# Gated linear attention on two batches per step with 64-token chunks, and a feed-forward in chunks of 128, in a six-layer decoder kernel

## The chip, the cores and the metric

The kernel runs on one core of a Trainium2 chip: TensorE (PE) with its weight loads (PEld), VectorE (DVE), ScalarE (ACT), GpSimd (POOL), and SyncE (SP), which here only issues DMAs. The metric is the device time of one execution in microseconds. Three runs of the kernel before took 2345.61 to 2353.78 us, with a median of 2347.36. All arithmetic that the text speaks of is fp32 unless it says otherwise.

## The reference, cut to what matters

Six blocks follow each other on x of shape (4, 256, 256), each with a residual and a layer norm: attention, cross-attention with a top-k mask, a mixture of experts, the linear attention, a second cross-attention, a second mixture of experts. The change touches the fourth, with 32 heads, key width 48 and value width 96:

```python
def step(S, inp):
    qt, kt, vt, gt, bt = inp
    S = S * jnp.exp(gt)[..., None, None]
    mem = jnp.einsum('bhk,bhkv->bhv', kt, S)
    delta = (vt - mem) * bt[..., None]
    S = S + jnp.einsum('bhk,bhv->bhkv', kt, delta)
    o = jnp.einsum('bhk,bhkv->bhv', qt * scale, S)
    return (S, o)
...
h = rmsnorm(x, rms1_w)
q = short_conv(h @ Wq, conv_q_w).reshape(b, t, H, DK)
k = short_conv(h @ Wk, conv_k_w).reshape(b, t, H, DK)
v = short_conv(h @ Wv, conv_v_w).reshape(b, t, H, DV)
q, k = (l2norm(q), l2norm(k))
g = -jnp.exp(A_log) * jax.nn.softplus(h @ Wa + dt_bias)
beta = jax.nn.sigmoid(h @ Wb)
o = gated_delta_rule(q, k, v, g, beta)
gate = (h @ Wg).reshape(b, t, H, DV)
o = rmsnorm(o, gnorm_w) * jax.nn.silu(gate)
o = o.reshape(b, t, VD) @ Wo
h2 = x + o
ff = rmsnorm(h2, rms2_w)
out = h2 + jax.nn.silu(ff @ W1) * (ff @ W3) @ W2
```

## The kernel before

It is written for bare engines: each engine has its own program, executed in the written order, and semaphores tie them together (`wait_ge` before, `then_inc` after an instruction). There is no scheduler; the order of each engine around the change is written out by hand in `gdn_pe`, `gdn_act`, `gdn_dve`, `gdn_pool` and `gdn_stream` (SP's loads).

The linear attention takes the recurrence in blocks. Inside a block the deltas solve a triangular system, so the kernel inverts a unit lower-triangular matrix per head and block; between blocks a state of 48x96 per head is carried. Before, a block is 128 tokens, a batch has two of them, and one iteration of the loop handles one batch and a group of four heads: 8 groups x 4 batches = 32 iterations, then two more steps that empty the pipeline (lines 1297 to 1300). An iteration interleaves three stages of three different iterations:

- *front*: the projections of k, q, v (line 1061 and 1070, 256 columns each), their short convolution (ScalarE writes the projection and its last tap, lines 1349 and 1350, VectorE adds three taps, line 1579), SiLU, the decays (GpSimd spreads g, line 1487, TensorE sums it, line 1128, ScalarE takes the exponential, line 1393), the products KK and QK (line 1120) and the masked matrices from them (lines 1672, 1689).
- *back*: the inverse. Four levels double the inverted blocks from 2 to 32 inside the 32x32 diagonal blocks: `level_y` (line 1091), a mask on VectorE (1588), `level_z` (1103), a subtraction (1595) and a 32x32-wise transpose (1599). Then 32 to 64 (lines 1209 to 1228), 64 to 128 (1237, 1249), the deltas of the first block (1259), the state (1270), its products with k and q (1279), the deltas of the second (1286) and the outputs (1293).
- *outp*: the gated norm (1604 to 1635), a transpose (1152) and the product with Wo (1141), which VectorE adds to `res` (1657).

Ahead of the loop x is normalised (`rms_act`, line 942, `rms_dve`, `rms_pe`) after `transpose_x_pe` and `store_xT_act` have already stored the plain transpose of x, as in every layer; then the tables of g and beta, and GpSimd clears buffers (lines 1457 to 1463). Behind it the feed-forward runs in eight chunks of 88 hidden columns: 16 groups up (line 1310), then 8 x 8 products down (line 1316). The weights of the last layer's experts are cast by GpSimd after the first layer (line 2166).

Of the kernel before, what the change touches and what calls it, by code (L numbers as in the profile page):

```python
# [27 lines left out]
class Steps:  # L28
# [9 lines left out]
    def wait(self, alone=False):  # L38
        self.eng.wait_ge(self.sem, self.base + self.k)
        if alone:  # L40
            self.eng.sem_inc(self.passed, 1)
# [10 lines left out]
def build(nc, A, out, stages=6, start=0):  # L52
    ctx = ExitStack()
    with ctx:
# [6 lines left out]
        ARENA = 26 * 1024  # L61
# [15 lines left out]
        bank = [ctx.enter_context(nc.psum_tensor(f"bank{i}", [P, 512], F32)) for i in range(8)]  # L77
# [63 lines left out]
        def store_xT_act(act, layer):  # L141
            n = 0
            for half in range(2):
                for c in range(DC):
                    n += 1
                    act.wait_ge(xT_blocks, 4 * layer + n)
                    act.activation(x_T[:, c, half * 512:(half + 1) * 512], bank[4 + 2 * c + half][:, :],
                                   ACT.Copy).then_inc(xT_ready, 1)
# [660 lines left out]
        HG = 4  # L809
        NG = H // HG  # L810
        KP = 64
        GV = HG * DV
        VC = GV // P
        PAD = 3
        CS = 4
        U = ST * HG
        BLK = 32
        FF, FC = 704, 8
        FP = FF // FC
        g3_wk = sb("g3_wk", [P, DC, HG, KP])  # L820
        g3_wq = sb("g3_wq", [P, DC, HG, KP])
        g3_wv = sb("g3_wv", [P, DC, GV])
        g3_wg = sb("g3_wg", [P, DC, GV])
        g3_wo = sb("g3_wo", [P, VC, D])
        g3_ab = sb("g3_ab", [P, DC, 2 * H])
# [3 lines left out]
        g3_ck = sb("g3_ck", [P, 2, H // 2, CS])  # L829
        g3_cv = sb("g3_cv", [P, H * DV // P, CS])  # L830
        below = sb("below", [P, P])
        upto = sb("upto", [P, P])
        lower = sb("lower", [P, P])
        minus_pairs = sb("minus_pairs", [P, BLK])
        ident_blk = sb("ident_blk", [P, BLK])
        quadrant = sb("quadrant", [P, 4, BLK])
# [4 lines left out]
        g3_sqx = wk("g3_sqx", [P, D])  # L841
        tabs = wk("tabs", [P, 4, NT, H])
        g3_t1 = wk("g3_t1", [P, NT, H])
        g3_t2 = wk("g3_t2", [P, NT, H])
        loop_at = arena_at[0]
        hb = wk("hb", [P, DC, S])
        tb = wk("tb", [P, 4, ST, HG])
        cwb = wk("cwb", [P, 2 + 2 + VC, CS])
        xk, xq = (wk(n, [P, 2, PAD + S]) for n in ("xk", "xq"))
        xv = wk("xv", [P, VC, PAD + S])  # L850
        yk, yq = (wk(n, [P, 2, S]) for n in ("yk", "yq"))
        yv = wk("yv", [P, VC, S])
        kS, qS = (wk(n, [P, 2, S]) for n in ("kS", "qS"))
        kM = wk("kM", [P, HG, S])
        vS = wk("vS", [P, VC, S])
        gM = wk("gM", [P, ST, HG, P])
        Dx = wk("Dx", [P, ST, HG, P])
        Dm = gM
        Am = wk("Am", [P, U, P])
        Pm = wk("Pm", [P, ST, HG, P])  # L860
        PT = wk("PT", [P, ST, HG, P])
        sq = wk("sq", [P, ST, 2 * HG, KP])
        ss = wk("ss", [P, ST, 2 * HG])
        rn = wk("rn", [P, ST, 2 * HG])
        rb = wk("rb", [P, ST, HG])
        cc = wk("cc", [P, ST, HG])
        cg = wk("cg", [P, HG])
        kdM = wk("kdM", [P, HG, P])
        kdN = wk("kdN", [P, HG, P])
        kq2 = wk("kq2", [P, 2, 2, P])  # L870
        rqb = wk("rqb", [P, ST, HG])
        gam = wk("gam", [P, HG])
        R = wk("R", [P, ST, HG, DV])
        KSs = wk("KSs", [P, HG, DV])
        T_c, TT_c = (wk(n, [P, U, BLK]) for n in ("T_c", "TT_c"))
        Yc = wk("Yc", [P, U, BLK // 2])
        Y2 = wk("Y2", [P, U, BLK])
        T64 = wk("T64", [64, U, 64])
        Y3 = wk("Y3", [64, U, 64])
        TTf = wk("TTf", [P, U, P])  # L880
        dl = wk("dl", [P, ST, HG, DV])
        S1 = wk("S1", [P, HG, DV])
        X = wk("X", [P, ST, HG, DV])
        sx = dl
        ms = wk("ms", [P, U])
        gt = wk("gt", [P, ST, GV])
# [1578 lines left out]
```

## Time and profile before

| what | value |
|---|---|
| median of three runs | 2347.36 us |
| the profiled execution | 2346.24 us, of which the span of instructions is 2344.5 us |
| TensorE, VectorE, ScalarE, GpSimd busy | 83%, 57%, 44%, 24% of the span |
| loop of the linear attention | from 496.88 us to 1951.2 us |
| mean granted TensorE clock | 0.912 |

The profile shows one execution. Times are from the start of the span. A TensorE row gives the start of the first and the end of the last of its matmuls; an fp32 product counts there as two matmul instructions (passes). "Granted clock" is the share of full TensorE speed in a stretch. The chain that ended last follows, from the last instruction back, what released each step.

### The profile page before, as it was taken

The page shows a single profiled execution, that of the slowest core. Times are in us where ns is not written, and L with a number is a line of the kernel's source. Part 1 is how long each engine was busy: PE and PEld are TensorE (multiplying, and loading weights), DVE is VectorE, ACT ScalarE, POOL GpSimd, SP SyncE. Part 2 cuts the span into 40 slices and gives each one's busy share as a digit, 9 for nine tenths or more (in the row PEclk, how much of TensorE's full clock was granted, in tenths as well). Part 3 has the DMA queues.
Part 4 walks back from the last instruction along what each step waited for, and adds up shares of the span by engine and source line. Part 5 has one row for each costly group of instructions (what it writes and reads, how often), then busy time and mean ns, then how long its engine had stood idle before and what let it go on. Part 6 is the DMA issues. An engine that isn't in the chain of part 4 may idle for free.

```text
span 2344.5 us, 72614 instructions
## 1 busy us (share of the span) xinstructions
PE 1937.1 (83%) x29760; PEld 1445.6 (62%) x29760; DVE 1326.3 (57%) x3271; ACT 1026.6 (44%) x2064; POOL 551.4 (24%) x776
## 2 busy tenths in 40 slices
PE   6998219769889989889889889899898887988874
PEld 4665115457777777777677677677677763555532
DVE  2654674445765666666756756756656632144368
ACT  3345102344554554554554554544545523133345
POOL 3100100023323333333333233233233220010023
PEclk9999558969999999999999999999999977999798
DMA  3000201100000000000000000000000001000000
GB/s 71 1 2 16 59 0 34 47 2 0 0 20 7 0 20 7 4 17 7 11 10 7 20 0 7 20 0 7 20 0 7 0 2 37 0 1 1 1 0 18
DMA packets 50311, 28.22 MB, mean 12 GB/s; under 512 B 27166, under 2 KB 49486, under 8 KB 50254
## 3 DMA queue, kind: packets, MB, share of 16 engines
q1 hardware_dynamic: 50254, 27.43, 4.4%
q8 instruction: 40, 0.66, 0.1%
q14 instruction: 17, 0.14, 0.0%
HBM read 26.37 MB, written 1.05 MB: 12 GB/s over the span
## 4 chain that ended last, share of the span: by engine, by line
PE 54%; DVE 23%; issue 12%; ACT 10%; POOL 1%; DMA 0%; DVEq 0%; ACTq 0%; POOLq 0%; SPq 0%
DVE arena L1579 8%; PE bank L1141 4%; PE bank L1120 3%; PE bank L1061 3%; PE bank L1293 3%; PE bank L290 2%; PE bank L743 2%; PE bank L1078 2%; PE bank L1310 2%; PE bank L340 2%; ACT L1323 2%; PE bank L1259 2%; PE bank L1270 2%; PE bank L1109 2%; PE bank L1286 2%
## 5 line engine op out<-in xcount | busy, mean ns | idle before, releaser
L1579 DVE SCALAR_TENSOR_TENSOR arena<-arena 128x256 f32<-128x256 f32 x672 | 329.9, 539 | 5.7
L1498 POOL TENSOR_TENSOR arena<-arena,quadrant 128x1024 f32<-128x1024 f32 x33 | 66.1, 2004 | 592.8 <-DVE arena L1599 592.8
L1120 PE MATMUL bank<-arena 128*128 128x128 f32 x1024 | 149.0, 290 | 18.3 <-ACT arena L1393 18.3
L1091 PEld LDWEIGHTS bank<-arena 32*32 32x32 f32 x8448 | 85.9, 106 | 125.3 <-issue 125.2
L1091 PE MATMUL bank<-arena 32*32 32x16 f32 x8448 | 97.0, 181 | 65.1 <-DVE arena L1599 62.5
L1349 ACT ACTIVATE arena<-bank 128x256 f32<-128x256 f32 x224 | 88.6, 395 | 136.5 <-PE bank L1070 69.3
L1120 PEld LDWEIGHTS bank<-arena 128*128 128x128 f32 x1024 | 126.9, 195 | 24.5 <-ACT arena L1393 21.4
L1440 ACT ACTIVATE arena<-bank 128x384 f32<-128x384 f32 x99 | 48.7, 492 | 197.8 <-PE bank L1286 115.7
L1657 DVE TENSOR_TENSOR res<-res,bank 128x512 f32 (+1 forms) x34 | 23.4, 688 | 178.1 <-PE bank L1141 178.1
L475 DVE TENSOR_REDUCE arena<-bank 128x2 f32<-128x512 f32 x128 | 80.8, 686 | 68.1 <-PE bank L290 68.0
L1078 PE MATMUL bank<-g_wg,arena 128*128 128x384 f32 x256 | 117.7, 591 | 0.0
L1678 DVE TENSOR_TENSOR arena<-bank,arena 128x384 f32<-128x384 f32 x33 | 18.4, 558 | 164.7 <-PE bank L1279 164.7
L1141 PE MATMUL bank<-g_wo,arena 128*128 128x256 f32 x408 | 110.0, 408 | 1.1 <-ACT arena L1402 1.1
L1518 POOL TENSOR_TENSOR arena<-arena,minus_pairs 32x256 f32<-32x256 f32 x128 | 81.6, 638 | 121.5 <-DVE arena L1672 115.9
L1350 ACT ACTIVATE arena<-bank,arena 128x256 f32<-128x256 f32 x224 | 110.1, 492 | 0.0
L1103 PEld LDWEIGHTS bank<-arena 32*32 32x32 f32 x8448 | 87.7, 109 | 33.0 <-issue 29.4
L1103 PE MATMUL bank<-arena 32*32 32x16 f32 x8448 | 99.8, 183 | 3.9 <-DVE arena L1588 2.3
L1070 PE MATMUL bank<-x_T,g_wv 128*128 x384 | 100.0, 396 | 0.0
L406 ACT ACTIVATE arena<-bank 128x512 f32<-128x512 f32 x128 | 67.6, 598 | 58.7 <-PE bank L328 58.7
L2300 POOL TENSOR_TENSOR res<-res,arena 128x512 f32<-128x512 f32 x32 | 37.4, 1168 | 228.0 <-DVE arena L2288 228.0
L328 PE MATMUL bank<-arena 32*128 32x256 f32 x512 | 87.9, 410 | 0.0
L1323 ACT ACT_TABLE_LOAD x66 | 84.7, 1283 | 2.0
(362 smaller groups left out, 4620.4 us busy)
## 6 DMA issues: line engine op xcount, KB each, us to landing
g_wv<-in_g_wv SPq DMA_DIRECT2D x8, 384.0 KB, 3.5
g_wg<-in_g_wg SPq DMA_DIRECT2D x8, 384.0 KB, 4.0
g_wo<-in_g_wo SPq DMA_DIRECT2D x8, 384.0 KB, 3.2
arena<-in_f_w SPq DMA_DIRECT2D x3, 704.0 KB
m_wi<-in_m_wi SPq DMA_DIRECT2D x16, 128.0 KB, 2.2
g_wk<-in_g_wk SPq DMA_DIRECT2D x16, 96.0 KB, 2.4
g_wq<-in_g_wq SPq DMA_DIRECT2D x16, 96.0 KB, 2.5
m_stage<-in_m_wgT SPq DMA_DIRECT2D x8, 176.0 KB
```

The lines of the kernel that those rows point to most:

```text
L328: ins = pe.matmul(bank[3 + u % RU][:, tc * S:(tc + 1) * S], a0_km[r, HC * c + hl, b * S + tc * P:b * S + (tc + 1) * P], a0_qm[r, x % 2, :] ...
L1070: ins = pe.matmul(bank[6 + m // 2][:, (m % 2) * S:(m % 2 + 1) * S], g3_wv[:, c, m * P:(m + 1) * P], h_T[:, c, bass.ds(b * S, S)], start=(c ...
L1078: ins = pe.matmul(bank[4 + st][:, 0:GV], hb[:, c, st * P:(st + 1) * P], g3_wg[:, c, :], start=(c == 0), stop=(c == DC - 1))
L1091: ins = pe.matmul(bank[0][r, u * 16:(u + 1) * 16].rearrange("p (b s) -> p b s", s=s), Am[r, u, BLK * q:BLK * q + BLK], TT_c[r, u, :].rearr ...
L1103: ins = pe.matmul(bank[1][r, u * 16:(u + 1) * 16], T_c[r, u, :], Yc[r, u, :], start=True, stop=True)
L1120: ins = pe.matmul(bank[dst + st][:, h * P:(h + 1) * P], src[:, h // 2, st * P:(st + 1) * P], kM[:, h, st * P:(st + 1) * P], start=True, st ...
L1141: ins = pe.matmul(bank[3][:, st * D:(st + 1) * D], oT[:, st, m, :], g3_wo[:, m, :], start=(m == 0), stop=(m == VC - 1))
L1323: act.add_instruction(mybir.InstLoadActFuncSet(name=nc.get_next_instruction_name(), engine=mybir.EngineType.Activation, act_func_set_id=6, ...
L1349: act.activation(x[:, m, PAD:], p, ACT.Copy)
L1350: ins = act.activation(y[:, m, :], p, ACT.Copy, scale=cwb[:, m0 + m, CS - 1:CS])
L1518: ins = pool.tensor_tensor(T_c[r, :, :], Am[r, :, BLK * q:BLK * q + BLK], minus_pairs[r, :].unsqueeze(1).to_broadcast([BLK, U, BLK]), ALU. ...
L1579: ins = dve.scalar_tensor_tensor(y[:, m, :], x[:, m, tap:tap + S], cwb[:, m0 + m, tap:tap + 1], y[:, m, :], ALU.mult, ALU.add)
```

## The change

What it does:

- A block (chunk) is 64 tokens. Two batches lie on the partitions together, batch parity in the upper and lower 64 rows, so one step handles two batches x 4 heads x 4 chunks (U = 16 units): 8 groups x 2 pairs = 16 steps, then two that empty the pipeline. All loops are unrolled.
- Projections of k, q, v take both batches at once (512 columns); weights are stored per group in one load each.
- KK and QK come from one product per unit on 64x64 tiles of the array (`products`). It yields QK already in the orientation in which the output product needs it (`PT`), so `transpose_P` falls away. The 64-to-128 merge of the inverse falls away too.
- The state is carried over four chunks, so there are three state updates and three reads (`from_state`, `outer`) instead of one, on 64x64 tiles, with VectorE forming `R - KS` and the sums between them.
- The L2 norm of q goes into the root-mean-square of the gated norm, that of k into `irk` and `cc`.
- PSUM banks 4 to 7 rotate by a written table, `SLOTS`; `take` makes TensorE wait for the reader of four slots earlier.
- Ahead of the loop, x isn't transposed for this layer, and eight DMAs bring `res` into the new token order; afterwards the second cross-attention's copies and four output DMAs put it back.
- The feed-forward has six chunks of at most 128; W1 and W3 are loaded before the loop, W2 after it.
- The last layer's expert weights are loaded and cast behind the loop (`moe1_cast_pool`, `moe1_stream`), into the arena.

The diff, cut to its core:

```diff
-        HG = 4
+        HG, CK, NC, NB = 4, 64, 4, 2
...
-        FF, FC = 704, 8
-        FP = FF // FC
+        LEVELS = (2, 4, 8, 16)
+        FF = 704
+        FC = -(-FF // P)
...
+        SLOTS = ("L0 0 D0, L1 0 D1, tv0 1 R0, tv1 1 R1, pk0 0 xk0, tv2 1 R2, tv3 1 R3, pk1 0 xk1, pq0 0 xq0, pq1 0 xq1, "
...
+        def take(pe, name, i, k=0):
+            n = slot[name, i] + k
+            if n >= 4:
+                after(pe, *held[n - 4])
+            return bank_of(name, i, k)
...
+                def project(name, blk):
...
+                    p = take(pe, name, i)
                     for c in range(DC):
+                        ins = pe.matmul(p[:, :], g3_kqv[:, c, blk * P:(blk + 1) * P],
+                                        h_T[:, c, i % 2 * 512:(i % 2 + 1) * 512]
+                                        .rearrange("p (c b t) -> p b c t", c=NC, b=NB), start=(c == 0), stop=(c == DC - 1))
...
+                def deltas(c):
...
+                    for h in range(HG):
+                        for b in range(NB):
+                            r = slice(CK * b, CK * b + CK)
+                            ins = pe.matmul(bank[2][r, h * DV:(h + 1) * DV], TTf[r, c * HG + h, :], R[r, c * HG + h, :],
+                                            start=True, stop=True)
...
+                def from_state(c):
+                    after(pe, f"Sa{c - 1}" if c > 1 else "S0", j)
...
+                def products(x):
+                    after(pe, "siluq", i)
+                    p = [take(pe, f"kk{x}", i, hh) for hh in range(2)]
...
+                    after(act, "yk1", i)
+                    after(act, "e3", i - 2)
+                    silu("siluk", lambda m: kq[i % 2][:, m, :, 0, :, :], yk, 2)
+                if back:
+                    after(act, "Y", j)
...
+                    after(pool, "gs3", j)
+                    pool.tensor_tensor(gt[:, :, :], gt[:, :, :], g3_gn[:, :].unsqueeze(1).to_broadcast([P, U, DV]),
+                                       ALU.mult).then_inc(G["gtw"], 1)
+                if front:
+                    after(pool, "A1", i)
+                    after(pool, "kdc", i)
+                    after(pool, "gtw", j)
...
+                if n != GDN_AT:
+                    transpose_x_pe(pe, n)
+                    pe.wait_ge(xT_ready, 4 * (n + 1 - (n > GDN_AT)))
```

The order on the engines, at the three places that the prediction speaks of. `x16` counts products here, of two passes each; "ISA" and "REGISTER_ALU" are bookkeeping.

TensorE before, from the merge of 32 to 64 to the deltas, in the last third of an iteration (`g_wo` is Wo, line 1120 is KK):

```order
L1209 MATMUL bank<-arena 32x32 x16
L1141 MATMUL bank<-g_wo,arena 128x256 x3
L1054 ISA
L1221 MATMUL bank<-arena 32x32 x16
L1228 MATMUL bank<-arena 32x32 x8
L1141 MATMUL bank<-g_wo,arena 128x256 x3
L1054 REGISTER_ALU
L1237 MATMUL bank<-arena 64x64 x8
L1054 REGISTER_ALU x2
L1120 MATMUL bank<-arena 128x128 x4
```

TensorE now, the same stretch of a full step: Y (line 1126), the last projection of v, Z (1135), transposed keys (1197), deltas (1150), transposed outputs (1227), outer products (1164), inner outputs (1177), state reads (1188):

```order
L1126 MATMUL ps<-arena 32x32 x32
L1078 MATMUL ps<-x_T,g_kqv 128x512 x2
L1135 MATMUL ps<-arena 32x32 x32
L1197 MATMUL ps<-ident,arena 128x128 x4
L1150 MATMUL ps<-arena 64x96 x8
L1197 MATMUL ps<-ident,arena 128x128 x4
L1227 MATMUL ps<-ident,arena 128x128 x3
L1164 MATMUL ps<-arena 64x96 x8
L1227 MATMUL ps<-ident,arena 128x128 x3
L1177 MATMUL ps<-arena 64x96 x8
L1188 MATMUL ps<-arena 64x96 x16
L1227 MATMUL ps<-ident,arena 128x128 x6
```

The merge has two groups instead of five, and it stands between projections instead of outputs and KK.

ScalarE now, in the same stretch: copies and last taps of the projections of v (lines 1383, 1384), SiLU of k (1388), Y2 (1471), TTf (1477), d0 (1395), the first state (1483), SiLU of q:

```order
L1383 ACTIVATE arena<-ps 128x2x256
L1384 ACTIVATE arena<-ps,g_cw 128x512
L1388 ACT_TABLE_LOAD
L1388 ACTIVATE arena<-arena 128x2x4x64 x2
L1471 ACTIVATE arena<-ps 32x512 x2
L1477 ACTIVATE arena<-ps 32x16x32 x2
L1395 ACTIVATE arena<-ps 128x384
L1483 ACTIVATE arena<-ps 128x384
L1388 ACTIVATE arena<-arena 128x2x4x64 x2
L1408 ACTIVATE arena<-ps 128x384
```

Before, the copies of the merge (lines 1409, 1421) stood behind the exponentials and squares of the front, not behind a projection of the same step.

VectorE now, at the end of a step: the third tap of v (line 1651), the last state read (1708 to 1712), the matrices A and PT from KK and QK (1734), the norm of q, an output, the last X, V (1849):

```order
L1651 SCALAR_TENSOR_TENSOR arena<-arena,g_cw 128x512 x3
L1708 TENSOR_TENSOR arena<-ps,arena 128x2x2x96
L1711 TENSOR_TENSOR arena<-arena 128x384
L1712 TENSOR_TENSOR arena<-ps,arena 128x2x2x96
L1734 TENSOR_TENSOR arena<-ps,arena 128x4x64 x8
L1839 TENSOR_REDUCE arena<-arena 128x16
L1841 TENSOR_SCALAR arena<-arena 128x16
L1756 TENSOR_TENSOR res<-res,ps 128x512
L1727 TENSOR_TENSOR arena<-arena,ps 128x384
L1849 STREAM_TRANSPOSE arena<-arena 128x512
```

Before, A (line 1672) stood ahead of the state's reads (1678); now it stands behind the last of them.

## Rows read from the trace of the kernel before

**Rows 1.** The page, part 1: engines, busy us (share of the span) and instructions.
```profile
PE 1937.1 (83%) x29760; PEld 1445.6 (62%) x29760; DVE 1326.3 (57%) x3271; ACT 1026.6 (44%) x2064; POOL 551.4 (24%) x776
```

**Rows 2.** Chain that ended last, in order of time: start us, us, what.
```profile
496.88 3.79 PE bank L1061 x8
...
542.20 1.79 PE bank L1293 x16
...
1849.13 1.79 PE bank L1293 x16
...
1946.28 4.23 PE bank L1141 x12
...
1962.68 56.89 PE bank L1310 x128
...
2021.02 27.91 PE bank L1316 x128
```

**Rows 3.** Windows: stretch, its us, busy us per engine (instructions), granted clock, DMA.
```profile
1238.92:1282.86 43.94, 39.42 (x786) 31.71 (x786) 27.72 (x68) 22.70 (x47) 13.96 (x19) 0.96 0.04 9
1251.70:1255.00 3.30, 3.30 (x70) 2.13 (x71) 3.23 (x9) 2.00 (x5) 0.00 (x0) 0.66 0.00 0
1902.00:1915.00 13.00, 10.02 (x413) 8.97 (x413) 3.95 (x10) 1.96 (x4) 0.99 (x2) 0.50 0.02 4
```

**Rows 4.** TensorE in order of time, one iteration of the loop: start us, us, line.
```profile
1240.54 1.92 PE L1061 MATMUL bank<-x_T,g_wk 128*128 x8
...
1251.70 0.72 PE L1091 MATMUL bank<-arena 32*32 32x16 f32 x64 [1.93 <-DVE arena L1599]
...
1259.64 1.09 PE L1135 MATMUL bank<-ident,arena 128*128 128x128 f32 x8
...
1267.44 0.69 PE L1209 MATMUL bank<-arena 32*32 32x32 f32 x32 [0.79 <-DVE arena L1599]
...
1268.07 1.56 PE L1141 MATMUL bank<-g_wo,arena 128*128 128x256 f32 x6
...
1272.08 1.14 PE L1237 MATMUL bank<-arena 64*64 64x64 f32 x16
```

**Rows 5.** The same view in layer 0, scores on 32-row groups and outputs on 32-column tiles.
```profile
101.10 0.37 PE L290 MATMUL bank<-arena 32*128 32x256 f32 x1
101.11 0.37 PE L328 MATMUL bank<-arena 32*128 32x256 f32 x1
...
102.82 1.08 PE L340 MATMUL bank<-arena 128*32 128x256 f32 x12
```

**Rows 6.** VectorE in order of time, the same iteration.
```profile
1257.87 2.55 DVE L1579 SCALAR_TENSOR_TENSOR arena<-arena 128x256 f32<-128x256 f32 x6
...
1281.11 0.56 DVE L1681 TENSOR_TENSOR arena<-arena 128x384 f32<-128x384 f32 x1
```

**Rows 7.** ScalarE in order of time, the same iteration.
```profile
1250.57 1.28 ACT L1370 ACT_TABLE_LOAD   x1
...
1262.61 1.08 ACT L1393 ACTIVATE arena<-bank 128x512 f32<-128x512 f32 x2
```

**Rows 8.** GpSimd in order of time, the same iteration.
```profile
1247.14 1.62 POOL L1492 TENSOR_TENSOR arena<-arena,g_gn 128x768 f32<-128x768 f32 x1 [1.27 <-DVE arena L1610]
...
1276.01 2.73 POOL L1518 TENSOR_TENSOR arena<-arena,minus_pairs 32x256 f32<-32x256 f32 x4 [3.50 <-DVE arena L1672]
```

**Rows 9.** VectorE, ScalarE and GpSimd in order of time, ahead of the loop.
```profile
457.69 2.67 DVE L122 TENSOR_SCALAR x_tok<-res,mv,rstd 128x256 f32<-128x256 f32 x8
...
462.82 0.42 ACT L942 ACTIVATE arena<-x_tok 128x256 f32<-128x256 f32 x1
...
487.64 0.18 POOL L1457 MEMSET arena<- 128x6 f32 x3 [231.08 <-ACT arena L1338]
...
489.56 6.99 POOL L1463 MEMSET arena<- 128x1024 f32 x14
```

**Rows 10.** Groups by line, the MoE weights: busy, mean ns, idle before, releaser.
```profile
L2166 POOL CAST m_gu<-m_stage 128x704 f32 x8 | 6.3, 790 | 15.3 <-DMA m_staged<-in_m_wdT 15.3
```

More of the change, by code:

```diff
@@ L36, in done, with wait @@
         self.k += 1
-    def wait(self, alone=False):
-        self.eng.wait_ge(self.sem, self.base + self.k)
+    def wait(self, alone=False, behind=0):
+        self.eng.wait_ge(self.sem, self.base + self.k - behind)
         if alone:
@@ new lines, in inner @@
+                def inner(c):
+                    after(pe, f"dl{c}", j)
+                    if c:
+                        after(pe, f"X{c - 1}", j)
+                    else:
+                        after(pe, "X3", j - 1)
+                    for h in range(HG):
+                        for b in range(NB):
+                            r = slice(CK * b, CK * b + CK)
+                            ins = pe.matmul(bank[3][r, h * DV:(h + 1) * DV], PT[j % 2][r, c * HG + h, :],
+                                            dl[r, c % 2, h, :], start=True, stop=True)
+                    ins.then_inc(G[f"o{c}"], 1)
@@ new lines, in gdn_pe @@
+                if outp:
+                    outputs_T(0)
+                if back:
+                    outer(0)
+                if outp:
+                    outputs_T(1)
+                if back:
+                    inner(0)
+                    from_state(1)
+                if outp:
+                    outputs_T(2)
+                    outputs_T(3)
+                if back:
+                    deltas(1)
+                    gates(0)
+                    outer(1)
+                    inner(1)
+                    gates(1)
+                    from_state(2)
@@ new lines, in gdn_pe @@
+                if front:
+                    products(0)
+                if back:
+                    deltas(2)
+                    gates(2)
+                    outer(2)
+                    inner(2)
+                if front:
+                    tok_kq("tkq0", 0, 1)
+                if back:
+                    from_state(3)
+                    gates(3)
+                if front:
+                    tok_kq("tkq1", 1, 1)
+                if back:
+                    deltas(3)
+                if front:
+                    products(1)
@@ L1411, in step @@
+                if outp:
+                    evict_oT(2)
+                    evict_oT(3)
+                if back:
+                    after(act, "og1", j - 1)
+                    gate(0)
+                    after(act, "o0", j)
+                    evict("d2", "dl2", dl[:, 0, :, :])
+                    gate(1)
+                    gate(2)
                 if front:
-                    ready("ss")
-                    act.activation(rn[:, :, :], ss[:, :, :], ACT.Ln).then_inc(L["rn_log"], 1)
@@ new lines, in gdn_dve @@
+                    add_state(2)
+                if front:
+                    conv_v((2,))
+                if back:
+                    from_state(3)
+                if front:
+                    for x in range(2):
+                        matrices(x)
+                        triangles(x)
+                    for x in range(2):
+                        after(dve, f"sqq{x}", i)
+                    after(dve, "ms", i - 2)
+                    st_.done(dve.tensor_reduce(ssq[i % 2][:, :], sqq[:, :, :], AX.X, ALU.add))
+                    st_.wait()
+                    dve.tensor_scalar(ssq[i % 2][:, :], ssq[i % 2][:, :], 1e-6, 1e-5 * DK, ALU.add, ALU.mult)\
+                        .then_inc(G["eq"], 1)
```

1367 lines of the change are left out of this document (687 added, 680 removed), and 16 rows, old and new, of tables (EVENTS, LOOP_SEMS, SLOTS).

## Prediction

> **What bounds the kernel now.** I read four views, in this order. The page's first part [rows 1]: TensorE (PE) is busy 83% of the span, VectorE (DVE) 57%, ScalarE (ACT) 44%, GpSimd (POOL) 24%. The chain that ended last, in order of time [rows 2], says where the span goes: the linear attention's loop begins at 496.88 us and its last output matmuls end at 1950.51; the addition behind them ends at 1951.2. So 1454 of the 2344.5 us are this loop, and the feed-forward behind it takes 56.89 + 27.91 us of TensorE alone. Between the end of the first iteration's last matmuls (542.20) and the same of the 31st (1849.13) lie 30 iterations: 43.6 us each, 87.1 us for two. The windows [rows 3] show what one is made of: TensorE 39.4 of 43.9 us, VectorE 27.7, ScalarE 22.7, GpSimd 14.0. TensorE is the bound, with 4.5 us of waits and a little lost clock (0.96 granted, where 1 is the upper of its two levels, 2.4 GHz, and 0.5 the lower, 1.2). So the question is what TensorE has to do per step of two batches, and how long it waits for the others inside such a step.
>
> **Prices.** An fp32 product runs as two passes. 128 passes of 512 columns take 56.89 us [rows 2]: 0.444 each, 0.87 ns per column; 256 columns cost half (8 in 1.92, the last one's drain included [rows 4]), so wide projections save nothing per column. A 128-column transpose costs 0.136, a 256-column output pass 0.25 (6 in 1.56), 64 passes on 32x32 tiles 0.70, 32 passes of 32 columns on two such tiles 0.69. A 64x64 tile alone takes 1.14 for 16 passes of 64 columns: 0.056 for the columns and about 0.012 on top. So 96 columns cost 0.095 and 128 columns 0.123 per pass and tile [rows 4].
>
> Whether the four 64x64 tiles run side by side no row shows directly; the nearest are in layer 0 [rows 5]. Matmuls on different 32-row groups begin 10 ns apart though each lasts 0.37, and 12 passes of 256 columns on three 32-column tiles take 1.08 where one after the other they would need 2.67. I take all tiles of a 64x64 group as concurrent; the other end is one at a time. The Trainium skill, "TensorE: Matmul & The Clock Gate", Part 3, says that matmuls start and end strictly in program order; by that, a tile's second pass would hold up the next tile, and at most two tiles would overlap. The trace disagrees: lines 290 and 328 issue four passes per row group in a row, yet one pass of each begins in turn. By that rule the sum below would be 5.4 us longer.
>
> **The change on TensorE, per step of two batches** (passes x price). Projections 28 x 0.444 = 12.4; gates 16 of 384 columns 5.3; decay exponents 4 x 0.444 = 1.8 (before, 8 for the same work: 3.6); levels 8 x 128 passes 11.2, as before; 40 transposes 5.5 (before 56: the probabilities are no longer transposed); outputs 24 x 0.25 = 6.0; the last block level, two groups of 64 passes, 2.8 (before five groups an iteration, some 7.7 in two, since the 64-to-128 merge falls away); KK and QK in one go, 32 passes over four tiles, 2 x 0.98 = 2.0 (before 64 passes of 128 columns and new weights, by the transposes' 0.136, 8.7); deltas and inner outputs 8 x 8 x 0.095 = 6.1; outer products 3 x 4 x 0.095 = 1.1; reads of the state 3 x 8 x 0.095 = 2.3. **Sum 56.5 us**, 62 with two tiles at a time, 79 with one. Two iterations of before hold 78.8.
>
> **The waits inside the step.** The chain from the first level (y0) to the next step's, each engine in its written order. Y and Z are the last block level; d, s, o, e with a chunk's number are deltas, outer products, inner outputs and state reads; g gates, tkq the transposed q, oT transposed outputs, kk the KK and QK product. Times count from y0:
> - Levels, value transposes, seven projections and Y fill TensorE to 26.8; VectorE's mask, subtraction and 128x512 transpose (0.42 + 0.42 + 0.71 by 1.05 ns per element from [rows 6]) lie beneath them.
> - Then Z waits for Y2, and ScalarE has in front of it the last projection's two copies (1.1), a table load of 1.28, and k's two SiLUs (1.1); with Y2's own two copies (1.1) [rows 7] Z starts at 31.4. TensorE idles 4.6.
> - Z, TTf's copies, d0, its copy, s0, S0: 36.2. ScalarE then does q's SiLUs, keys, X0, keys (3.5), and oT3 waits for the bank that the last frees: 39.7. d1, g0, s1, o1, g1, e2, kk0 to 46.5.
> - VectorE reaches state read 2 at 46.6 behind the norm of k; d2, g2, s2, o2, tkq0, the state's addition, e3: 53.1.
> - VectorE's third tap of v (three of 0.69) sits before state read 3; behind that (1.7) come A0 and PT0 (four of 0.42), and the gate g3 needs the bank that PT0 frees: 57.9. Idle 4.8. Then g3, tkq1, d3, kk1: 61.6.
> - GpSimd weights the last gate (1536 wide, twice row L1492's 1.62) and builds the next W, four pieces of 32x512 (1.2 each, from 2.73 for four of 256) and one addition of 1.0 [rows 8]: 70.3; VectorE's transpose: 71. TensorE's outputs and next exponents end at 70.2, so the two meet.
>
> So 71 us, 15 of them idle on TensorE. The clock comes on top: behind a wait of 1.93 [rows 4] the granted clock was 0.66 over the next 3.3 us [rows 3], which loses 0.34 x 3.3 = 1.1. For two waits of nearly 5 us a step I estimate 1.5 each: 3. **A step: 74 us against 87.1.** VectorE (some 43 a step), ScalarE (some 29) and GpSimd (24) stay below that.
>
> **The sum.** Steps 2 to 15 are full: 14 x 74 = 1036. Step 0 has no back half (36: seven pairs of copies, three taps each, A, W in a row), step 1 no outputs (70), step 16 only level and state (50: its 32x32 levels stand with nothing between, as behind 1902 us), step 17 only outputs (17). Loop 1209 against 1454.3: **-245**.
> - Ahead of the loop: layer 3 no longer transposes x, so the squares begin when the first of x's eight tiles is written (about 458.1) instead of at 462.82 [rows 9]: -4.7. GpSimd's clearing of 7.0 us (and 1.9 before it) goes; four small matmuls, two exponentials and one decay product (2.0) come: -5.6. The eight transfers that move x and the copy of it (2048 wide, 4.3 by row L1492 of [rows 8]) lie beside the projections of a and b. Bounds: 0 if they land late, -11.
> - Feed-forward: 12 groups of 8 passes instead of 16, six chunks down instead of eight: a quarter of 56.89 + 27.91, **-21.2**. Its third weight matrix lands under the norm's 11 us, as all three do now.
> - The MoE weights come behind the loop instead of early. Casts and their waits were 6.3 + 15.3 and the same again at most for the second matrix [rows 10]; about 64 us of feed-forward cover them. Uncovered they would cost some 30. Four output transfers instead of one: +1.
>
> -245 - 10 - 21 + 1 = -275. The profiled execution took 2346.24 us (span 2344.5), 1.1 below the median of the runs shown, 2347.36; so **2070 us**.
>
> **Rivals.**
> - *Forecast, a step of 70 to 79* (2014 to 2140): 0.57.
> - *Tiles queue, or the clock stays low behind d0, a step of 84.* Two tiles at a time add 5.4; the 20 us of TensorE work between d0 and kk1 at half clock would add 20, of which the idle time absorbs half. 14 x 10 and 12 at the edges: about 2220. For it: every product of the state now hangs between two copies. Against it: the iteration before, with its own waits, holds 0.96 on average [rows 3]. 0.24. The Trainium skill's strict order, named above, would lead here.
> - *The waits overlap better, a step of 64*: Z's and g3's waits shrink because ScalarE runs ahead of my order. 14 x 10 and 15: about 1915. Against it: both stand in written order. 0.15.
> - *Slower: half clock throughout.* In the emptying loop, 1902 to 1915 us, TensorE was busy 10.0 of 13 us on just such short matmuls with waits between, and was granted 0.50 [rows 3]. With 56.5 doubled and 8 of waiting a step takes 121, the loop some 1970, the kernel about 2830. It decides from a step of 92, where 56.5/c + 15 reaches 92: a mean clock c of 0.73 in the steady steps. Against it: the loop before has 0.96 with the same 32x32 levels, and projections still stand between them. 0.04.
>
> A change of 0.3% is what a measurement of this kernel can tell. All but the last rival are faster: faster 0.95, same 0.01, slower 0.04. From 1965 to 2200 holds eight in ten: it leaves out most of the third case and the upper half of the second.
>
> **What would show it.** TensorE's products of 64x64: deltas near 0.8 us a group, KK and QK near 1.0. The step from one last outer line to the next near 74 us, TensorE busy 57 to 62 of it at 0.9 or more; two idle stretches over 3 us, one ended by ScalarE's Y2 copies, one by VectorE's PT0. Feed-forward near 42.7 and 20.9. Wrong would be a step ended by GpSimd alone, 64x64 groups above 1.2 us, a clock under 0.8, or waits of TensorE that no engine ends.

## The result and the profile after

Four runs of the changed kernel took 2259.25 to 2269.05 us, median 2260.61; the kernel before, run beside it, has a median of 2346.49 (2344.23 to 2353.78, four runs). The ratio is 0.9636 with a 95% interval of 0.9605 to 0.9668. The change is faster, by 86 us and not by the 276 forecast; 2261 lies outside the range, 1965 to 2200. The profiled execution took 2269.05 us, with a span of 2267.3.

The page's first part, the clock granted in its 40 slices, and the queue that brings instructions (packets, MB, share), which answer to [rows 1]:

```profile
PE 1710.5 (75%) x29484; PEld 1119.9 (49%) x29484; DVE 1157.3 (51%) x2245; ACT 751.7 (33%) x1397; POOL 493.8 (22%) x420
...
PEclk9999557977788888888888887888888778899897
...
q8 instruction: 230, 3.77, 0.7%
```

TensorE's share fell from 83% to 75%, though it is still the busiest, and its clock in the loop stands at 7 to 8 tenths. The loop runs from 479.03 to the end of the last output matmuls at 1882.33: 1403.3 us, where 1209 were forecast and 1454 had been needed. From one step's first outer product (line 1164) to the next takes 85.3 us on average over the fourteen full steps (567.81 to 1762.61), where the forecast said 74. The windows (length, busy us of PE, PEld, DVE, ACT, POOL with their instructions, granted clock, DMA share, GB/s) show all full steps, and of one step the stretch from its first level to Y, to be held against [rows 3]:

```profile
597.36:1798.30 1200.94, 937.89 (x22402) 631.91 (x22400) 646.60 (x1013) 407.85 (x762) 357.81 (x213) 0.84 0.04 11
1115.26:1148.45 33.19, 30.27 (x1060) 18.18 (x1061) 15.67 (x26) 6.75 (x13) 7.14 (x5) 0.74 0.02 4
```

The first window holds the full steps from the start of one step's front to the next, 85.8 us each. 937.89 / 14 is 67.0 us of TensorE a step, where 56.5 at the upper clock were summed, and 18.8 us are idle, where 15 were expected. So both parts are too large. TensorE in order of time (start, us, line) shows where, in the step of which the second window is a part:

```profile
1115.26 1.26 PE L1099 MATMUL ps<-arena 32*32 32x16 f32 x128 [1.45 <-DVE arena L1849]
...
1117.26 0.87 PE L1110 MATMUL ps<-arena 32*32 32x16 f32 x66
1119.15 1.04 PE L1110 MATMUL ps<-arena 32*32 32x16 f32 x62 [1.03 <-issue]
1120.13 3.78 PE L1078 MATMUL ps<-x_T,g_kqv 128*128 128x512 f32 x4
...
1126.08 0.64 PE L1110 MATMUL ps<-arena 32*32 32x16 f32 x54
1128.31 1.19 PE L1110 MATMUL ps<-arena 32*32 32x16 f32 x74 [1.58 <-issue]
...
1143.03 1.98 PE L1078 MATMUL ps<-x_T,g_kqv 128*128 128x512 f32 x4
...
1156.93 1.92 PE L1135 MATMUL ps<-arena 32*32 32x32 f32 x64 [4.94 <-ACT arena L1471]
...
1174.19 1.05 PE L1209 MATMUL ps<-arena 64*64 64x128 f32 x32
1176.88 0.89 PE L1150 MATMUL ps<-arena 64*64 64x96 f32 x16 [1.63 <-DVE arena L1711]
...
1186.94 2.90 PE L1219 MATMUL ps<-g_wg,x_T 128*128 128x384 f32 x4 [4.04 <-DVE arena L1734]
```

Four things can be read here. Z (line 1135) waits 4.94 us for ScalarE's Y2 copies and the last gate (line 1219) 4.04 us for VectorE's PT0: these two waits were forecast, at 4.6 and 4.8. The products on 64x64 tiles cost what was forecast (deltas 0.89, KK and QK 1.05, forecast 0.8 and 1.0); KK and QK lie on all four tiles, and two at a time would have taken 2.0 by the forecast's price, so the four do run side by side. But a group of level products stops in its middle for more than a microsecond, twice, with "issue" as the reason: no engine ends that wait. And the same four passes of a projection take 3.78 us at 1120.13 and 1.98 at 1143.03; at 1120.13 the granted clock is 0.50 (1120 to 1124 us).

TensorE's waits over the full steps (us in total, times, longest), by what ended them:

```profile
PE ps L1135 <- ACT arena L1471: 69.2, 14, 4.9
PE ps L1219 <- DVE arena L1734: 56.5, 14, 4.0
PE ps L1110 <- issue: 38.6, 42, 2.0
...
PE ps L1150 <- DVE arena L1711: 22.8, 14, 1.7
...
PE ps L1099 <- issue: 7.7, 16, 0.8
```

3.3 us a step are waits inside the level groups that end with "issue". What else differs there is the code itself. The next lines are the DMA view of the kernel before, 1000 to 1800 us, which is all loop, and then of the changed kernel in the stretch of levels above (packets, MB, share of 16 engines):

```profile
DMA packets 12654, 6.72 MB, mean 8 GB/s; under 512 B 8664, under 2 KB 12654, under 8 KB 12654
...
q1 hardware_dynamic: 12654, 6.72, 3.2%
```

```profile
q8 instruction: 8, 0.13, 1.7%
```

All packets of the first are on the data queue: in 800 us of its loop the kernel before loads no instruction at all; the unrolled kernel loads eight pieces of 16 KB in these 33 us. That gave the two theories. **Supply**: unrolled, TensorE's code comes in too slowly for the level groups, which are 128 passes and 128 weight loads in little more than a microsecond. **Clock**: each wait leaves TensorE at half clock behind it, for longer than the forecast's 1.5 us of loss. The rival of both is the **chain**: ScalarE, VectorE and GpSimd set the step, and TensorE would only wait elsewhere.

### The profile page after: what moved, and what is told of

It reads as the page before. It is cut to its first block and busy times, and to the rows that moved or that the text cites. A ratio compares the mean times of both kernels' runs of the same rounds, so it can differ in the third digit from the quotient of the medians.

```text
span 2267.3 us, 66053 instructions
## 1 busy us (share of the span) xinstructions
PE 1710.5 (75%) x29484; PEld 1119.9 (49%) x29484; DVE 1157.3 (51%) x2245; ACT 751.7 (33%) x1397; POOL 493.8 (22%) x420
## 3 DMA queue, kind: packets, MB, share of 16 engines
HBM read 27.44 MB, written 1.05 MB: 13 GB/s over the span
## 5 line engine op out<-in xcount | busy, mean ns | idle before, releaser
L1651 DVE SCALAR_TENSOR_TENSOR arena<-arena,g_cw 128x512 f32<-128x512 f32 x336 | 287.6, 910 | 12.8 <-ACT arena L1384 12.8
L1078 PE MATMUL ps<-x_T,g_kqv 128*128 128x512 f32 x448 | 268.8, 733 | 2.5 <-issue 2.5
L1219 PE MATMUL ps<-g_wg,x_T 128*128 128x384 f32 x256 | 119.8, 598 | 60.5 <-DVE arena L1734 60.5
L1099 PEld LDWEIGHTS ps<-arena 32*32 32x32 f32 x8192 | 88.0, 117 | 113.6 <-DVE arena L1849 46.5
L1110 PE MATMUL ps<-arena 32*32 32x16 f32 x8192 | 103.5, 189 | 45.0 <-issue 43.7
L1110 PEld LDWEIGHTS ps<-arena 32*32 32x32 f32 x8192 | 92.1, 118 | 81.6 <-issue 80.3
L1099 PE MATMUL ps<-arena 32*32 32x16 f32 x8192 | 96.5, 188 | 46.3 <-DVE arena L1849 33.2
L1078 PEld LDWEIGHTS ps<-x_T,g_kqv 128*128 128x128 f32 x448 | 90.1, 222 | 78.3 <-issue 75.0
L480 DVE TENSOR_REDUCE arena<-ps 128x2 f32<-128x512 f32 x128 | 80.8, 686 | 68.4 <-PE ps L295 68.3
L1150 PE MATMUL ps<-arena 64*64 64x96 f32 x1024 | 73.1, 296 | 32.4 <-DVE arena L1711 27.5
L1238 PE MATMUL ps<-g_wo,arena 128*128 128x256 f32 x384 | 92.7, 392 | 3.3 <-ACT arena L1399 2.6
L333 PE MATMUL ps<-arena 32*128 32x256 f32 x512 | 88.0, 411 | 0.0
```

Of the source, the lines that this page charges most:

```text
L333: ins = pe.matmul(bank[3 + u % RU][:, tc * S:(tc + 1) * S], a0_km[r, HC * c + hl, b * S + tc * P:b * S + (tc + 1) * P], a0_qm[r, x % 2, :] ...
L480: dve.tensor_reduce(a0_qtok[:, b * ST:(b + 1) * ST, c * P + g * GR + HC * DH + hl], bank[u % RU][:, :].rearrange("p (a n) -> p a n", a=ST) ...
L1078: ins = pe.matmul(p[:, :], g3_kqv[:, c, blk * P:(blk + 1) * P], h_T[:, c, i % 2 * 512:(i % 2 + 1) * 512] .rearrange("p (c b t) -> p b c t" ...
L1099: ins = pe.matmul(bank[0][r, u * 16:(u + 1) * 16].rearrange("p (b s) -> p b s", s=half), Am[r, u, q % 2 * BLK:(q % 2 + 1) * BLK], V_c[r, u ...
L1110: ins = pe.matmul(bank[1][r, u * 16:(u + 1) * 16], W_c[r, u, :], Yc[r, u, :], start=True, stop=True)
L1150: ins = pe.matmul(bank[2][r, h * DV:(h + 1) * DV], TTf[r, c * HG + h, :], R[r, c * HG + h, :], start=True, stop=True)
```

## The experiments

Each run's kernel time, its step (mean of fourteen, from one first outer product to the next), and the stretch from the first level to the start of Y (mean of the fourteen full steps), the last two from the trace of its profiled execution. The time is the median of four executions for the change, reorder2 and reorder2_fill, and one execution for the others; the four of the change lie within 10 us. The three versions with "pairs" in their name leave out the weights of every odd unit in the level groups.

| run | us | step | first level to Y |
|---|---|---|---|
| the change | 2260.6 | 85.3 | 31.6 |
| fill | 2190.3 | 79.6 | 30.3 |
| y2_early | 2202.8 | 81.2 | 31.0 |
| pt0_early | 2154.1 | 78.3 | 30.4 |
| pairs | 2060.9 | 72.6 | 19.5 |
| split | 2251.1 | 84.2 | 30.6 |
| pairs_padded | 2245.1 | 84.1 | 30.9 |
| y2_pt0 | 2112.9 | 76.0 | 31.4 |
| y2_pt0_gates | 2127.5 | 76.6 | 31.4 |
| reorder | 2106.2 | 74.4 | 32.4 |
| reorder2 | 2067.0 | 72.5 | 32.3 |
| pairs_fill | 2008.9 | 68.6 | 19.5 |
| reorder2_fill | 2069.9 | 73.0 | 32.2 |
| strip | 2282.1 | - | - |

The last column is the main finding: 30 to 32 us on average in every version that issues all the instructions, in whatever order and at whatever clock (single steps lie between 28 and 35), and 19.5 where the level groups have half of them. In y2_pt0_gates and the three versions named reorder it holds one gate more.

### Work in place of the waits

```diff
+def fill(n, name, i_):
+    after(pe, name, i_)
+    for _ in range(n):
+        pe.matmul(bank[2][:, :], below[:, :], h_T[:, 0, 0:512], start=True, stop=True)
...
+fill(1, "dl3", j - 1)      # level_y(0)
+fill(6, "dl3", j - 1)      # last_z
+fill(4, "dl2", j)          # gates(3)
```

> Nothing is taken away: 11 products of 512 columns (0.89 us each at the upper clock, some 9.8 us a step) are added on TensorE, 1 ahead of the first level, 6 ahead of Z, 4 ahead of the last gate, into a free bank, so that TensorE works while it would wait. Clock theory (the waits put TensorE at half clock for 7 to 10 us behind each, and that is what the step of 85.8 us has over the forecast's 74): the clock of the steady steps rises from 0.84 to above 0.92, the Z group falls from 1.92 to about 1.3 and the last gate from 2.90 to about 1.6, and in spite of the added work the step falls to 77 to 82, the kernel from 2261 to 2140 to 2200. Rival, the step is set by the chain through ScalarE, VectorE and GpSimd: clock up, time unchanged within 15 us (longer waits instead). Rival, instruction supply alone holds the clock down: clock stays at 0.82 to 0.86 and the kernel is slower, 2265 to 2330.

Windows and TensorE in order of time, of the run fill:

```profile
643.00:1678.00 1035.00, 911.47 (x21091) 580.70 (x21090) 599.59 (x936) 376.24 (x703) 326.84 (x194) 0.96 0.04 13
1082.01:1110.35 28.34, 25.01 (x1061) 15.80 (x1061) 15.66 (x26) 6.76 (x13) 7.13 (x5) 0.94 0.02 5
```

```profile
1085.64 0.94 PE L1115 MATMUL ps<-arena 32*32 32x16 f32 x90 [1.13 <-issue]
...
1119.18 1.20 PE L1141 MATMUL ps<-arena 32*32 32x32 f32 x64
```

Nothing is taken away, some 10 us of work is added to each step, and the kernel is 70 us faster. The clock rises from 0.84 to 0.96, Z takes 1.20 instead of 1.92. So the half clock behind the waits is real: without it the step is 5.7 us shorter. But the waits on "issue" stay at the upper clock too, 3.3 us a step inside the level groups as before, and the stretch of levels gives up only 1.3 of its 31.6 us: the clock is not what makes it long.

### One wait taken away at a time

The order on ScalarE, in short:

```diff
 xv0, xv1
+Y2 copies (2)
 xv2
 siluk
-Y2 copies (2)
```

> ScalarE's two Y2 copies go ahead of the last projection's copies, the table load and k's SiLUs. Z then starts when the last projection ends (0 instead of 4.9 us of wait); the first transpose of k waits for the SiLUs instead, some 2.3 us, and d0 comes 3.3 us earlier. Chain alone: 14 steps by 3.3, about 2215. Clock theory on top: the half-clock stretch behind Z shrinks from 10 us to 3 to 7, worth another 2 to 4 a step: 2160 to 2190. If only the order of ScalarE behind it counts (TTf, d0 late by as much): 2255 to 2265.

VectorE's calls, in short:

```diff
 from_state(2)
+matrices(0); triangles(0)
 conv_v((1,)); add_output(2); add_state(2); conv_v((2,)); from_state(3)
-matrices(0); triangles(0)
 matrices(1); triangles(1)
```

> VectorE makes A0 and PT0 (four products of 0.42) ahead of v's second tap instead of behind the third and state read 3, so that the bank for the last gate is free some 5 us earlier. The 4.0 us wait of the last gate goes. Chain alone: at most 14 x 4, about 2205, less where state read 3 or the third tap is now later. Clock theory: the 6.8 us of half clock behind that wait go as well, another 3 a step: 2160 to 2175. If GpSimd's end of the step (last gate's weighting, W, V) sets the time: 2245 to 2265, with a longer wait of the first level.

TensorE in order of time, first of y2_early, then of pt0_early:

```profile
1122.46 1.20 PE L1135 MATMUL ps<-arena 32*32 32x32 f32 x64
1126.26 1.12 PE L1197 MATMUL ps<-ident,arena 128*128 128x128 f32 x4 [2.60 <-ACT arena L1388]
1127.33 1.54 PE L1150 MATMUL ps<-arena 64*64 64x96 f32 x16
```

```profile
1125.42 1.56 PE L1219 MATMUL ps<-g_wg,x_T 128*128 128x384 f32 x4
```

With Y2 early, Z no longer waits, and the transposes of k wait 2.60 us for the SiLUs instead, as worked out; the deltas behind still run at half clock (1.54 for the 0.89 of above). The step falls by 4.1, little more than the chain's 3.3, and the kernel's 2202.8 lies between the two ranges expected: of 2 to 4 us of clock a step, 0.8 came. With PT0 early the gate does not wait and takes 1.56 instead of 2.90; the step falls by 7.0, the wait of 4.0 and 3.0 more. The half clock behind that wait can account for them: in the changed kernel the 9.06 us from 1186.94 to 1196 were granted 0.68, which by estimate loses 0.32 x 9.06 = 2.9. The kernel's 2154.1 us are 6 below the range. Together (y2_pt0, below) they are worth 9.3 of the sum's 11.1.

### Half the instructions, and the same number again

```diff
-for u in range(U):
+for u in range(0, U, 2):
...
-    ins = pe.matmul(bank[1][r, u * 16:(u + 1) * 16], W_c[r, u, :], Yc[r, u, :], ...)
+    ins = pe.matmul(bank[1][r, u * 16:(u + 2) * 16], W_c[r, u, :], Yc[r, u:u + 2, :], ...)
```

> Each level group has 64 products of 32 columns instead of 128 of 16: the same columns, half the instructions, with the weights of the even head of each pair, so the inverse is wrong. The group's own time is expected between 0.8 and 1.3 us at the upper clock, as the 64 products of 32 columns of Y take 1.2 now. If the idle stretches inside z groups (2.8 us a step, and 0.6 inside y groups) come from the supply of instructions: they fall below 0.5 a step, the half clock that follows the second one goes too, and the step falls by 3.4 + some 4, to 77 to 79, the kernel to 2140 to 2170. If they come from something else in the group (banks, tiles, data): they stay at 2 or more a step and the kernel stays above 2225.

Behind each such group the run pairs_padded puts empty passes:

```diff
+for u in range(0, U, 2):
+    for q in range(4):
+        r = slice(BLK * q, BLK * q + BLK)
+        pe.matmul(bank[2][r, 0:2], minus_pairs[r, :], ident_blk[r, 0:2], start=True, stop=True)
```

> The level groups of the run with pairs (64 passes of 32 columns; the inverse is wrong), and behind each 64 empty passes of 2 columns into a free bank: the number of instructions of the changed kernel, almost without their work. Supply of instructions: the idle inside the level groups comes back, the stretch from the first level to Y takes 30 us or more again (19.3 with pairs, 33.2 in the changed kernel), step 83 to 87, kernel 2235 to 2275. Only the work of the passes counts: 8 groups by at most 0.7, step 72.6 to 78, kernel 2060 to 2145, no idle inside the groups.

TensorE in order of time in the run pairs, then TensorE's waits of pairs_padded between 700 and 1600 us (10.7 steps; line 1094 is the empty passes, 1118 the z groups):

```profile
1102.22 0.75 PE L1099 MATMUL ps<-arena 32*32 32x32 f32 x64 [1.33 <-DVE arena L1849]
...
1103.71 0.75 PE L1110 MATMUL ps<-arena 32*32 32x32 f32 x64
1104.39 1.99 PE L1078 MATMUL ps<-x_T,g_kqv 128*128 128x512 f32 x4
```

```profile
PE ps L1094 <- issue: 15.6, 17, 1.7
...
PE ps L1118 <- issue: 12.8, 18, 1.4
```

With half the instructions a group takes 0.75 us, the waits on "issue" all but vanish (one of 1.4 us between 700 and 1500 us), the projections run at the upper clock, and the stretch takes 19.5 us. The kernel gained far more than expected: 12.7 us a step, where 7.4 were put on supply. With empty passes of two columns in place of the other half, 30.9 us are back, the step returns to 84.1 and the waits to some 2.7 us a step, now in whichever group the code runs out. The number of instructions sets this stretch, not what they compute. Of the 12.7 us between the change and pairs the groups' own work is 8 x (1.26 - 0.75) = 4.1; the other 8.6 are supply, with the half clock that it brings.

### The same instructions, spread

The calls on TensorE, in short:

```diff
-level_z(0); project("pk0", 0)
+project("pk0", 0, 0); level_z(0); project("pk0", 0, 1)
-level_z(1); project("pk1", 1)
+project("pk1", 1, 0); level_z(1); project("pk1", 1, 1)
```

> The two products of pk0 and of pk1 are put apart, one ahead of z0 (z1) and one behind, so that 0.9 us more lies between a y group and its z group; nothing is added or taken away. If TensorE's code comes in at a limited rate (in the stretch of levels of the early-PT0 run about one piece of 16 KB in 3.45 us, 128 passes with their weight loads), the stretch from the first level to Y holds some 8.8 pieces and takes 30 us however its parts are ordered: the idle moves to other groups, the step stays at 83 to 86, the kernel at 2240 to 2265. If the idle belongs to a z group that follows a y group too closely, it goes: 2.8 us and the half clock behind it, step 77 to 81, kernel 2150 to 2200.

TensorE's waits between 700 and 1600 us in split (10.7 steps; line 1100 the y groups, 1111 the z groups):

```profile
PE ps L1100 <- issue: 12.9, 18, 1.3
...
PE ps L1111 <- issue: 10.3, 21, 0.8
```

In the z groups this wait fell from 2.8 to 1.0 us a step, in the y groups it rose from 0.6 to 1.2, and the stretch is still 30.6 us: a rate, not a place. Step 84.2, kernel 2251, as supply has it.

### The rate by itself

```diff
 pe.wait_ge(g3_masks, 1)
+for u in range(128):
+    for q in range(4):
+        r = slice(BLK * q, BLK * q + BLK)
+        pe.matmul(bank[2][r, u % 32 * 16:(u % 32 + 1) * 16], ident_blk[r, :], minus_pairs[r, 0:16], ...)
```

> The disputed cost by itself: ahead of the loop, between layer 3's transposes and the projection of a and b, TensorE gets 512 further products of 16 columns on 32x32 tiles in a row (1024 passes of the kind and price of a level group, into a free bank, no wait between them). By their work: 0.0098 us each at the upper clock (1.26 for 128), 10 us; 0.015 each at the lower (1.91), 15 us. By the supply of code, 128 passes in 3.45 us: some 27 us, 23 where the first pieces have been fetched ahead, with idle stretches that no engine ends; kernel longer by as much.

TensorE in order of time, the strip:

```profile
457.35 2.78 PE L1055 MATMUL ps<-minus_pairs,ident_blk 32*32 32x16 f32 x256 [0.88 <-ACT x_T L971]
462.92 1.90 PE L1055 MATMUL ps<-minus_pairs,ident_blk 32*32 32x16 f32 x128 [2.79 <-issue]
466.93 1.90 PE L1055 MATMUL ps<-minus_pairs,ident_blk 32*32 32x16 f32 x128 [2.10 <-issue]
470.38 1.90 PE L1055 MATMUL ps<-minus_pairs,ident_blk 32*32 32x16 f32 x128 [1.55 <-issue]
```

This is the cleanest reading of the study. 256 passes run at 11 ns each, then the strip goes in pieces of 128 passes, 16 KB of code, one every 3.45 us: 27 ns a pass, 25.3 us for the 1024 instead of 10 at the upper clock, and the kernel is 21.5 us longer than the change. The clock does not explain it: the pieces were granted 0.50 (462.90 to 482.60 us), and at that level the work of one is the 1.90 us shown, 15 ns a pass. Now the stretch of levels can be estimated: 8 x 128 level passes, 12 transposes and 24 projection passes are 1060, or 8.3 pieces by 3.45: 28.6 us. The means in the table, 30.3 to 32.4, lie 2 to 4 above that; what the rest of them is was not taken apart. The run fill, at 0.94 of the clock, needs 28.3 in the step shown, one of its shortest.

### Versions that keep all the work

> Both reorderings together, Y2's copies early on ScalarE and A0, PT0 early on VectorE. The two waits lie at different places of the step, each with its own stretch of half clock, so the gains add: 85.3 - 4.1 - 6.9 = 74.3 a step, kernel 2090 to 2115. If the chain at the end of the step (GpSimd's W, VectorE's transpose) or the levels' stretch takes it up: 2120 to 2155.

> The two reorderings, and two of the four gates moved into the stretch of levels (one ahead of y3, one behind Y), the other two to the places of the first two; KK and QK's second half ahead of d3. If the stretch of levels is set by the supply of instructions, the gates' 2.7 us of TensorE with 32 passes cost next to nothing there, and the place that they leave is won: 2.5 to 4 a step on top of the two reorderings, kernel 2035 to 2070. If it is set by TensorE's work or by the other engines: no gain over the two reorderings, 2090 to 2120.

y2_pt0 came out at 2112.9, in its range, its step at 76.0, where 74.3 were expected. In y2_pt0_gates one gate lies in the stretch of levels, and the stretch did not grow (31.4 in both), as supply has it; but the kernel lost 15 us, outside both ranges. TensorE in order of time there:

```profile
1112.78 1.56 PE L1188 MATMUL ps<-arena 64*64 64x96 f32 x32 [5.23 <-DVE arena L1722]
```

State read 3 waits 5.23 us for state 2's addition, which on VectorE stands behind A0, PT0 and v's second tap: what had been hidden by the gates was now on the path. The expectation had not followed VectorE's queue. Mending that order gave reorder, and ScalarE's order on top gave reorder2:

```diff
 matrices(0); triangles(0)
-conv_v((1,)); add_output(2); add_state(2); conv_v((2,)); from_state(3)
-matrices(1); triangles(1)
+add_state(2); add_output(2); from_state(3)
+matrices(1); triangles(1); conv_v((1, 2))
```

> The run with two gates moved, and VectorE's order mended: state 2's addition and state read 3 ahead of v's second and third tap, A1 and PT1 ahead of both as well. The 5.2 us wait of state read 3 goes (back to about 1), and W, which waits for A1, comes earlier. If the stretch of levels is set by the supply of code and has swallowed the two gates: step 75.5 - 4 to 6, 69 to 72, kernel 2035 to 2080. If the chain of chunk to chunk (state read, delta, addition) sets the second half whatever VectorE's order: 74 to 76, kernel 2105 to 2130.

> The same, and on ScalarE the copies of k (keys) and of the first deltas ahead of q's SiLUs, so that the banks for the last two transposed outputs come free some 2 us earlier and d1's copy is not late: 1.5 to 2.5 a step on top of the run before, kernel 2005 to 2060 and about 0.87 to 0.88 of the kernel before. If the second half's chain runs through something else: same as the run before within 10 us.

reorder took 2106.2, 26 us above its range: the first level now waits 3.3 us a step for W. reorder2 took 2067.0 (four runs, 2064.93 to 2070.24), a ratio of 0.8796 to the kernel before (0.8769 to 0.8823), still 7 us above its range. It leaves out nothing and beats both kernels, at a step of 72.5 of which 32.3 are the stretch of levels.

### Both causes at once

> The level groups with half the instructions (pairs; the inverse is wrong) and the eleven filling products ahead of the first level, Z and the last gate. With pairs alone 17 of the 72.6 us of a step run at half clock, behind Z's and the last gate's wait. If the two causes (supply of code, half clock behind waits) are all that the forecast lacked, filling gives back some 6 of the 8.5 us: step 65 to 68, clock 0.97 or more, kernel 1955 to 1995; the forecast's own terms for such a step are 74 less 3 of clock less 5.6 of half as many level passes, 65.4. If the other engines' chain takes up what TensorE gains: step 70 to 73, kernel 2025 to 2065.

> The last reordered version with three filling products (2.7 us at the upper clock) where the first level waits 3.3 us for GpSimd's W and VectorE's transpose; nothing else. Clock theory: the half clock over the first levels and projections (some 10 us behind that wait) goes, 2 to 4 us a step, kernel 2067 to 2010 to 2040. If the supply of code sets the stretch of levels whatever the clock: the same levels wait for code instead, 2055 to 2075.

Windows of pairs_fill, and its longest waits of TensorE between 700 and 1500 us (11.7 steps):

```profile
700.00:1500.00 800.00, 722.26 (x13041) 451.18 (x13035) 538.66 (x846) 334.10 (x624) 298.75 (x178) 1.00 0.04 14
```

```profile
PE ps L1156 <- DVE arena L1719: 19.6, 12, 1.7
PE ps L1233 <- ACT arena L1425: 15.2, 22, 0.7
PE ps L1194 <- DVE arena L1727: 12.1, 12, 1.0
```

With the clock at 1.00 and one wait of 0.5 us on "issue" in all, the step is 68.6, 4.0 below pairs, and 3.2 above the 65.4 that the forecast's terms give: neither the expected 65 to 68 nor the chain's 70 to 73. Of the 3.2, 0.4 are the level groups (8 x 0.75 against 8 x 0.70) and 2.6 the waits above that the forecast's chain did not have (the second delta 1.6, state read 3 1.0). This run also shows TensorE's work by itself: busy 722.26 us less 115.09 of filling products is 52.1 a step, and with the 4.1 that the level groups saved 56.2, against 56.5 summed. In reorder2_fill the filler took the wait and raised the clock, and the kernel took 2069.9 (ratio 0.8809, 0.8774 to 0.8843), the same as reorder2. TensorE's waits in that run, 700 to 1500 us, say why:

```profile
PE ps L1115 <- issue: 31.8, 34, 1.7
```

The same run without the filler had 16.1 us of this wait in 900 us. Where the supply sets the stretch, a better clock turns into more waiting for code.

## Why the prediction was wrong

The direction and the TensorE sum held; **the step that failed is "A step: 74 us against 87.1"**, and in it the first item of the chain, "Levels, value transposes, seven projections and Y fill TensorE to 26.8". By that item Y starts some 23.6 us after the first level (26.8 less one projection and Y). Measured are 31.6: the supply of code, which no term of the sum held, though the prediction itself named "waits of TensorE that no engine ends" as what would make it wrong.

- *The 85.3, by place.* First level to Y: 31.6 against 23.6, +8.0. Y to Z: 8.3 on average against 7.8, +0.5 (1148.45 to 1156.93 in the step shown). Z to the next step's first level: the rest, 45.4 against 42.6 with the forecast's 3 us of clock, +2.8. Together 11.3. The runs agree on the sizes: 8.6 for supply (pairs), 4.0 for the clock behind the waits where 3 were put (pairs to pairs_fill), some 2.6 of waits for the second delta and state read 3, less 8 x 0.14 for level groups that were cheaper as work than priced: 11.1.
- *The prices.* The tiles of 64x64 run four at a time (KK and QK 1.05); the rival of queueing tiles fell. A level group of 128 passes took 1.26 at the upper clock, forecast 1.40. Its price from [rows 4] was right as work and blind as supply: those rows come from a loop that loaded no code in the 800 us shown.
- *The two waits.* 4.9 and 4.0 against 4.6 and 4.8: right in place, cause and size.
- *The clock.* The forecast carried 1.1 us of loss over from the one row of a 1.93 us wait [rows 3] and took 1.5 for a wait of 5. With PT0 early, a wait of 4.0 and 3.0 of clock went together. Of the second rival, a clock that stays low behind the waits was right as a mechanism; its 84 for the step came near the 85.3, but for another reason in the main. The half clock throughout, the slower rival, did not come: 0.84, above its 0.73.
- *The edges of the loop.* Step 1 took 83.5 (forecast 70) and step 16 some 67 (50): they have the levels too. Step 0 34.8 (36), step 17 17 (17).
- *Ahead of the loop* -17.9 against -10.3. The moved squares (-4.6) came as forecast, and GpSimd's clearing and what takes its place nearly so (-6.2 for -5.6); 4.8 us were won before the layer begins, in lines that the change did not touch, and 2.1 by a and b's projection at a better clock.
- *Feed-forward and what follows*, by groups in order of time:

```profile
1895.25 43.62 PE L1340 MATMUL ps<-x_T,arena 128*128 128x512 f32 x96 [0.78 <-ACT x_T L971]
1940.33 23.92 PE L1347 MATMUL ps<-arena 128*128 128x256 f32 x96 [1.46 <-DVE arena L1864]
...
1974.28 14.02 PE L1987 MATMUL ps<-ctx_T,x_wk 64*128 64x512 f32 x16 [0.69 <-ACT x_T L153]
```

43.62 and 23.92 against 42.7 and 20.9. The second is a price taken from the wrong shape: the passes before had 88 rows and took 0.218 each [rows 2], those after have 128, and 0.25 us each is what the output passes of that shape had shown [rows 4]. The next layer's key projection ran at half clock in this execution (14.02, before 7.13). The MoE weights were hidden, as forecast.

The Trainium skill, "Runtime: NRT & Kernel Launch", section "Instruction fetch mechanics", says that code comes in blocks of 16 KB, 256 instructions, fetched while the block before runs, that this is hidden because an engine issues more slowly than the blocks arrive, and that kernels prefer full unrolling. The block size agrees with the strip (128 passes and their loads a piece). That it is hidden does not: 27 ns a pass by supply, 11 to 15 by work.

What stays open: why a piece comes every 3.45 us and not sooner. No run changed that, and none put the changed step back into a loop: that a loop would be free of this rests on the kernel before, which loaded no code.

## What to carry to other kernels

When a loop is unrolled, price its densest stretch twice: by the work, and by the number of instructions at the rate at which code arrives; a price read inside a loop does not hold the second. A stretch that takes the same time in every order and at every clock is set by something that none of these touch, so look at "issue" waits and at the instruction queue. And a wait of TensorE costs more than itself: here a wait of 4 us took 7 with it.

## What the hardware showed unexpectedly

Adding 10 us of useless TensorE work to each step made the kernel 70 us faster (fill), and adding 2.7 us where code was the limit changed nothing (reorder2_fill).

GpSimd holds up VectorE where both work at once. VectorE's and then GpSimd's operations in order of time, in the changed kernel's step above:

```profile
1167.42 0.56 DVE L1711 TENSOR_TENSOR arena<-arena 128x384 f32<-128x384 f32 x1
...
1175.03 1.79 DVE L1711 TENSOR_TENSOR arena<-arena 128x384 f32<-128x384 f32 x1
```

```profile
1174.51 1.90 POOL L1586 TENSOR_TENSOR arena<-arena 128x1024 f32<-128x1024 f32 x1 [8.83 <-DVE arena L1818]
1176.36 2.21 POOL L1589 TENSOR_TENSOR arena<-arena 128x1024 f32<-128x1024 f32 x1
```

The same subtraction takes 0.56 us alone and 1.79 beside GpSimd's products, and ends some 0.4 us after the first of them: the second delta's wait of 1.63 us comes from there. The Trainium skill, "SBUF — State Buffer", section "Who interferes with whom", describes a port pair that the two share as an exclusive lock, for VectorE operations with two SBUF inputs; these rows agree.
